# A LoRA weight kernel on one core: padding cleared by ScalarE, late blocks placed by DMAs, a threshold chain and three remainders moved

## The chip, the cores and the metric

The kernel runs on one core of a Trainium2 chip. The metric is device time in microseconds (us) of that core for one execution; lower is better. A core has TensorE (matrix products out of SBUF into the eight banks of PSUM), VectorE and ScalarE (element work on both memories), GpSimd, and SyncE, whose queue here issues the loads and stores that 16 DMA engines carry out. The engines run side by side and wait for each other by semaphores.

## The reference, cut to what matters

```python
# x: 64 x 32 x 512, weight: 512 x 512, lora_A: 64 x 512, lora_B: 512 x 64, weights: 16 x 32 x 32
lora_delta = lora_B @ lora_A * (32.0 / 64)
cb = codebook / max(abs(codebook))               # 64 levels, in the order given
scale = exp(scale_log)                           # one per row and group of 128 columns
normalized = (weight + lora_delta) / scale
thresholds = (cb[:-1] + cb[1:]) * 0.5
quantized = cb[searchsorted(thresholds, normalized, side='left')]
w = (quantized - normalized) + normalized
w_eff = w * scale + lora_delta
x = x + x @ w_eff.T
x = x + einsum('bct,bcd->bdt', x, weights[itok])  # one of 16 32 x 32 matrices per batch row
```

## The kernel before, in words

The 2048 rows of x are 16 groups of 128 rows (four batch rows each), loaded as eight pairs. The second step is made first: for every group, a 128 x 128 matrix `blocks` holds the four chosen 32 x 32 matrices (plus identity) on its diagonal. They come from one TensorE product, the **pick** (`halves` by the 0/1 matrix `chosen`), which VectorE transposes into `turned_pick`; copies place the four squares (q = 0 to 3) of the first eight groups ("first half"), and later those of the last eight ("late blocks"), into the cleared `blocks`. The **LoRA product** is four products of 128 x 512, from `lora_sb`, whose lower 64 rows are zero padding; ScalarE keeps them as `delta`.

The **z phase** makes z = x times blocks, turned, pair by pair: `make_z(p)` is eight TensorE tiles into two PSUM banks (three pairs of banks take turns). ScalarE rounds them to `z_hi` (`round_z`), TensorE subtracts `z_hi` from the banks by a product with the negative identity (`less_high`), and ScalarE copies the remainder to `z_lo` (`low_z`). A pair's banks are free for the pair three later once its `z_lo` is there.

Beside it VectorE makes the effective weight, plus identity, in four tiles u of 128 rows: `add_lora`, `normalize`, then eight thresholds, each worth a step, added up in `acc`; `make_fixed` and `add_identity` make the part that isn't quantized, `make_eff` writes `eff` in four pieces. For tile 0 each threshold is a comparison (`step_over`, L678) and an addition (L691) on VectorE alone (`add_plain`). For tiles 1 to 3 they are two chains of four: VectorE cuts (`cut_first`, `cut_link`), ScalarE adds the next step (`raise_links`), in turns. `turn(u)` transposes `eff` on TensorE, ScalarE rounds it to `m_hi`, VectorE makes the remainder `m_lo` (`low_m`).

Then 16 **products** of 128 x 512, four per tile, each of three passes of four: m_hi by z_lo, m_hi by z_hi, m_lo by z_hi. ScalarE copies each result to SBUF (`copy_out`), SyncE stores it; the last one is in two halves. The turn of the next tile stands inside the fourth product of a tile, ahead of its third pass.

Each engine works through its instructions in the order in which the program's text gives them; nothing else sets the order. SyncE's queue issues experts, LoRA, x0, w0, x1, x2, w1, x3, x4, w2, w3, x5 to x7.

Of the kernel before, what the change touches and what calls it, by code (L numbers as in the profile page):

```python
# [12 lines left out]
P = 128  # L13
# [19 lines left out]
N_OUT = OC * NB  # L33
WARM_UP = 5
HALF_RT = RT // 2
TURN0_AFTER = 6
CHAINS = 2
# [8 lines left out]
OUT_BANKS = (1, 6, 7, 2, 3, 4, 5)  # L46

def build(nc, x, tokens, weight, levels, lora, experts, out):  # L50
# [3 lines left out]
    with ExitStack() as ctx:  # L54
# [145 lines left out]
        def own_block(q, first):  # L200
            return blocks[q * C:(q + 1) * C, first:first + HALF_RT, q * C:(q + 1) * C
                          ].rearrange("p r (h d) -> p r h d", h=2)

        def turned_block(q, first):
            return turned_pick[q * C:(q + 1) * C, :, :, first:first + HALF_RT].rearrange("p d h r -> p r h d")

# [103 lines left out]
        def _(act):  # L310
# [25 lines left out]
            keep_delta(0)  # L336
            act.wait_ge(late_blocks_clear, 1)
# [15 lines left out]

            def raise_links(i):
                for chain in range(CHAINS):
                    s = chain * LINKS + i
# [13 lines left out]

            for p in range(PAIRS):
                round_z(p)
                if p >= 1:
                    low_z(p - 1)
                if p == TURN0_AFTER:
                    high_m(0)
            raise_links(1)
            copy_out(0)
            raise_links(2)
            low_z(PAIRS - 1)  # L380
            raise_links(3)
# [21 lines left out]
        def _(pe):  # L403
# [9 lines left out]

            def make_z(p):
                pe.wait_ge(x_in[p], 16)
# [4 lines left out]
                if p == PAIRS // 2:  # L420
                    pe.wait_ge(late_blocks_clear, 1)
                    pe.wait_ge(late_blocks_ready, PB)
# [37 lines left out]
            def product(n):  # L460
# [36 lines left out]
            pe.wait_ge(minus_ready, 1)  # L497
            for p in range(PAIRS):
                make_z(p)
                if p >= 1:  # L500
                    less_high(p - 1)
                if p == TURN0_AFTER:
# [9 lines left out]
        def _(dve):  # L512
# [51 lines left out]
            while s >= 1:  # L564
# [80 lines left out]
            def low_m(u):  # L645
# [34 lines left out]

            def add_plain(u):
                dve.wait_ge(normed[u], 1)
                stepped = [step_over(u, 0), step_over(u, 1)]
                make_fixed(u)
                need(stepped[0])
                a = run(V.scalar_tensor_tensor(acc[:], jump[:, 0], base[:, 0:1], norm[:, u], ALU.add, ALU.subtract))
                stepped.append(step_over(u, 2))
                add_identity(u)
                for s in range(1, SLOTS):
                    need(max(a, stepped[s]))  # L690
                    a = run(V.tensor_tensor(acc[:], acc[:], jump[:, s % 4], ALU.add))  # L691
                    if s + 2 < SLOTS:
                        stepped.append(step_over(u, s + 2))
                return a

# [20 lines left out]
            dve.wait_ge(slots_found, SLOTS)  # L716
            make_eff(0, add_plain(0))
# [40 lines left out]
```

## Time and profile before

| | |
|---|---|
| time, median of 3 runs | 80.66 us (79.92 to 80.94) |
| time of the profiled execution | 80.32 us |
| its span, first to last instruction | 78.5 us |
| busy: TensorE, VectorE, ScalarE | 73.3 (93%), 55.0 (70%), 48.2 (61%) |
| share of the chain that ended last: TensorE, ScalarE, VectorE | 86%, 6%, 3% |
| granted clock of TensorE, mean | 1.000 |

Times of rows are microseconds from the span's start. An instruction's duration covers its whole passage; the next of its engine can start up to a tenth of a microsecond or more before it ends, so a group of several shows what each one adds. TensorE's ends are modelled.

### The profile page before, as it was taken

To read this page: it belongs to the slowest core of one execution; us is meant where nothing else is said; L and a number is where in the kernel's file an instruction comes from. 1 tells how busy PE (TensorE), PEld (TensorE's weight loads), DVE (VectorE), ACT (ScalarE), POOL (GpSimd) and SP (SyncE) were. 2 spreads that over 40 slices of the span, in tenths; PEclk is the share of its full clock that TensorE was granted. 3 is DMA by queue.
4 is the path that set the end of the run, shared out by engine and by line. 5 is a ranking of instruction groups with operands and counts; after the bars stand their busy time and mean duration, and the time that the engine had idled before them with its cause. 6 is when DMAs were issued, how large, how long until landed. Compare 5 with 4: busy or idle time off the path is not lost.

```text
span 78.5 us, 1129 instructions
## 1 busy us (share of the span) xinstructions
PE 73.3 (93%) x384; PEld 60.5 (77%) x384; DVE 55.0 (70%) x157; ACT 48.2 (61%) x70; POOL 1.9 (2%) x9
## 2 busy tenths in 40 slices
PE   4899999599999999999999999999999999999960
PEld 4644469499999998888887888887888878888950
DVE  4897999999999926496999989999989511000000
ACT  1964779978888898999218695328882333320320
POOL 4500000000000000000000000000000000000000
PEclk9999999999999999999999999999999999999999
DMA  1599999990000000030330303330232032133041
GB/s 20 194 319 374 404 401 387 382 373 22 0 8 0 0 0 0 0 134 0 134 138 8 134 0 141 126 134 22 112 131 104 31 134 104 38 134 134 27 173 67
DMA packets 5526, 9.90 MB, mean 126 GB/s; under 512 B 656, under 2 KB 944, under 8 KB 5520
## 3 DMA queue, kind: packets, MB, share of 16 engines
q1 hardware_dynamic: 5328, 9.77, 33.9%
q10 hardware_dynamic: 192, 0.06, 0.3%
q8 instruction: 3, 0.05, 0.3%
q14 instruction: 3, 0.02, 0.1%
HBM read 5.63 MB, written 4.19 MB: 125 GB/s over the span
## 4 chain that ended last, share of the span: by engine, by line
PE 86%; ACT 6%; DVE 3%; issue 2%
PE ps L452 56%; PE ps L429 14%; PE ps L411 6%; PE ps L436 5%; ACT blocks L341 3%; PE ps L491 3%; PE ps L447 2%; ACT z_hi L346 1%; ACT delta L329 1%; DVE halves L529 1%; DVE halves L527 1%; ACT x_sb L399 0%; DVE chosen L533 0%; DVE lora_sb L530 0%; DVE chosen L528 0%
## 5 line engine op out<-in xcount | busy, mean ns | idle before, releaser
L452 PE MATMUL ps<-z_hi,m_lo 128*128 128x512 f32 (+1 forms) x68 | 17.6, 381 | 0.0
L452 PE MATMUL ps<-z_lo,m_hi 128*128 128x512 f32 (+1 forms) x68 | 17.4, 378 | 0.0
L452 PE MATMUL ps<-z_hi,m_hi 128*128 128x512 f32 (+1 forms) x68 | 17.4, 377 | 0.0
L369 ACT ACTIVATE x_sb<-ps 128x512 f32<-128x512 f32 x15 | 8.9, 593 | 13.4 <-PE ps L452 13.4
L429 PEld LDWEIGHTS ps<-blocks,x_sb 128*128 128x128 f32 x128 | 15.3, 192 | 0.9 <-issue 0.5
L429 PE MATMUL ps<-blocks,x_sb 128*128 128x128 f32 x128 | 15.4, 275 | 0.0
L662 DVE SCALAR_TENSOR_TENSOR kept<-norm,top,raised 128x512 f32<-128x512 f32 x18 | 12.7, 748 | 3.2 <-ACT raised L359 3.1
L452 PEld LDWEIGHTS ps<-z_lo,m_hi 128*128 128x128 f32 x68 | 12.2, 188 | 2.8 <-ACT m_hi L364 0.6
L452 PEld LDWEIGHTS ps<-z_hi,m_hi 128*128 128x128 f32 x68 | 12.4, 188 | 2.4
L452 PEld LDWEIGHTS ps<-z_hi,m_lo 128*128 128x128 f32 x68 | 12.1, 188 | 2.2
L359 ACT ACTIVATE raised<-kept,top_step 128x512 f32<-128x512 f32 x18 | 12.1, 716 | 1.1 <-DVE kept L662 1.0
L346 ACT ACTIVATE z_hi<-ps 128x1024 fp32r<-128x1024 f32 x8 | 8.1, 1026 | 2.3 <-PE ps L429 2.3
L350 ACT ACTIVATE z_lo<-ps 128x1024 fp32r<-128x1024 f32 x8 | 8.1, 1018 | 0.0
L436 PE MATMUL ps<-z_hi,minus_ident 128*128 128x512 f32 x16 | 5.6, 433 | 0.9 <-ACT z_hi L346 0.9
L647 DVE TENSOR_TENSOR m_lo<-ps,m_hi 128x512 fp32r<-128x512 f32 x4 | 2.8, 688 | 3.9 <-ACT m_hi L364 3.9
L364 ACT ACTIVATE m_hi<-ps 128x512 fp32r<-128x512 f32 x4 | 2.4, 600 | 5.0 <-PE ps L447 5.0
L411 PE MATMUL ps<-lora_sb 128*128 128x512 f32 x8 | 5.0, 786 | 0.0
L710 DVE SCALAR_TENSOR_TENSOR eff<-acc,scale,fixed 128x128 f32<-128x128 f32 x16 | 4.6, 347 | 0.5
L691 DVE TENSOR_TENSOR acc<-acc,jump 128x512 f32<-128x512 f32 x7 | 4.8, 684 | 0.0
L411 PEld LDWEIGHTS ps<-lora_sb 128*128 128x128 f32 x8 | 2.3, 282 | 3.3 <-issue 3.3
L678 DVE TENSOR_SCALAR jump<-norm,top,top_step 128x512 f32<-128x512 f32 x8 | 4.2, 541 | 0.1
L406 PE MATMUL ps<-one_w 128*128 128x128 f32 x10 | 2.5, 437 | 1.1 <-DVE one_w L525 1.1
(79 smaller groups left out, 57.4 us busy)
## 6 DMA issues: line engine op xcount, KB each, us to landing
x_sb<-in_x SPq DMA_DIRECT2D x8, 512.0 KB, 7.6
out<-x_sb SPq DMA_DIRECT2D x15, 256.0 KB, 2.4
w_sb<-in_weight SPq DMA_DIRECT2D x4, 256.0 KB, 7.2
lora_sb<-in_lora SPq DMA_DIRECT2D x1, 256.0 KB, 3.6
out<-x_sb SPq DMA_DIRECT2D x2, 128.0 KB, 1.9
halves<-in_experts SPq DMA_DIRECT2D x1, 64.0 KB, 2.0
levels_sb<-in_levels ACTq DMA_DIRECT2D x1, 40.0 KB, 1.9
tok_sb<-in_tokens ACTq DMA_DIRECT2D x1, 16.0 KB, 2.2
```

Of the source, the lines that this page charges most:

```text
L346: nc.scalar.activation(pair(z_hi, p), z_rows_in_psum(p), ACT.Copy).then_inc(z_hi_ready[p], 1)
L350: nc.scalar.activation(pair(z_lo, p), z_rows_in_psum(p), ACT.Copy).then_inc(z_lo_ready[p], 1)
L359: nc.scalar.activation(raised[:, chain], kept[:, chain], ACT.Identity, bias=top_step[:, s:s + 1]).then_inc(link_raised, 1)
L369: nc.scalar.activation(out_sb[:, n], out_bank(n), ACT.Copy).then_inc(out_copied, 1)
L411: nc.tensor.matmul(ps[:, LORA_BANKS[u]], lbt_sb[:, u * P:(u + 1) * P], la_sb, start=True, stop=True).then_inc(lora_ready, 1)
L429: last = nc.tensor.matmul(z_bank(r)[:, g], x_sb[:, r, g * P:(g + 1) * P], blocks[:, r], start=(g == 0), stop=False, skip_group_check=True)
L436: last = nc.tensor.matmul(z_bank(r), minus_ident[:], z_hi[:, :, r * P:(r + 1) * P], start=False, stop=True, skip_group_check=True)
L452: made = nc.tensor.matmul(dst, mm[:, u, g * P:(g + 1) * P], zz[:, g, n_cols], start=first and g == 0, stop=last and g == G - 1)
L662: made = V.scalar_tensor_tensor(kept[:, chain], norm[:, u], top[:, s:s + 1], raised[:, chain], ALU.is_gt, ALU.mult)
L678: return run(V.tensor_scalar(jump[:, s % 4], norm[:, u], top[:, s:s + 1], top_step[:, s:s + 1], ALU.is_gt, ALU.mult))
L691: a = run(V.tensor_tensor(acc[:], acc[:], jump[:, s % 4], ALU.add))
L710: V.scalar_tensor_tensor(eff[:, u % 2, group], acc[:, group], scale[:, u, g:g + 1], fixed[:, u, group], ALU.mult, ALU.add).then_inc(eff_re ...
```

## The change

Five things are altered. Clearing the padding of `lora_sb` goes from VectorE to ScalarE, ahead of ScalarE's clearing of `blocks`. The four copies of late blocks on ScalarE become four DMAs of SyncE's queue, between the loads of x3 and x4, behind waits for the cleared late blocks and for `pick_turned`; `turned_pick` is laid out as group, half, column, so that a square's row of 32 numbers lies together. Thresholds 0 to 3 of tile 0 become a chain with ScalarE, whose three raises stand between the copies of the first pairs. The remainders `z_lo` of pairs 5, 6 and 7 are subtracted by VectorE within tile 1, without `less_high` and without ScalarE's copy. And the turn of tile 0 moves from behind pair 6 into the last pair, between its two groups; the warm-up of TensorE has six products instead of five.

```diff
-WARM_UP = 5
+WARM_UP = 6
+DVE_LOW = (5, 6, 7)
...
-        turned_pick = sb("turned_pick", [P, HD, 2, RT])
+        turned_pick = sb("turned_pick", [P, RT, 2, HD])
...
             load_x(3)
+            sp.wait_ge(late_blocks_clear, 1)
+            sp.wait_ge(pick_turned, 1)
+            for q in range(PB):
+                sp.dma_start(own_block(q, HALF_RT), turned_block(q, HALF_RT)).then_inc(late_blocks_ready, 16)
             load_x(4)
...
+            nc.scalar.activation(lora_sb[R:].rearrange("p (o n) -> p o n", n=P),
+                                 ident[R:].rearrange("p (o n) -> p o n", o=1).broadcast_to([P - R, (T + O) // P, P]),
+                                 ACT.Copy, scale=0.0).then_inc(lora_padded, 1)
             clear_blocks(0).then_inc(blocks_clear, 1)
...
-            for q in range(PB):
-                nc.scalar.activation(own_block(q, HALF_RT), turned_block(q, HALF_RT), ACT.Copy
-                                     ).then_inc(late_blocks_ready, 1)
...
-            for p in range(PAIRS):
+            for p in range(PAIRS - 1):
                 make_z(p)
-                if p >= 1:
+                if p >= 1 and p - 1 not in DVE_LOW:
                     less_high(p - 1)
-                if p == TURN0_AFTER:
-                    turn(0)
-            product(0)
-            less_high(PAIRS - 1)
-            for n in range(1, N_OUT - 1):
+            make_z(PAIRS - 1, between=lambda: turn(0))
+            for n in range(N_OUT - 1):
                 product(n)
...
-            V.memset(lora_sb[R:], 0.0).then_inc(lora_padded, 1)
...
-                    V.transpose(turned_pick[:].rearrange("p d h r -> p (d h r)"), ps[:, PICK_BANK]
-                                ).then_inc(pick_turned, 1)
+                    V.transpose(turned_pick[:].rearrange("p r h d -> p d h r"), ps[:, PICK_BANK].rearrange(
+                        "p (d h r) -> p d h r", h=2, r=RT)).then_inc(pick_turned, 1)
...
+            def low_z(p):
+                dve.wait_ge(z_hi_ready[p], 1)
+                V.tensor_tensor(pair(z_lo, p), z_rows_in_psum(p), pair(z_hi, p).bitcast(F32), ALU.subtract
+                                ).then_inc(z_lo_ready[p], 1)
...
                 start_chains(u)
+                if u == 1:
+                    low_z(DVE_LOW[0])
                 low_m(u - 1)
                 make_fixed(u)
                 cut_links(u, 1)
+                if u == 1:
+                    low_z(DVE_LOW[1])
                 add_identity(u)
                 cut_links(u, 2)
+                if u == 1:
+                    low_z(DVE_LOW[2])
```

TensorE at the end of the z phase, from pair 6 on, before: L429 is `make_z`, L436 `less_high`, L447 `turn`, L452 the products.

```order
L429 MATMUL ps<-blocks,x_sb 128x128 x8
L436 MATMUL ps<-z_hi,minus_ident 128x512 x2
L447 MATMUL ps<-ident,eff 128x128 x4
L429 MATMUL ps<-blocks,x_sb 128x128 x8
L436 MATMUL ps<-z_hi,minus_ident 128x512 x2
L452 MATMUL ps<-z_lo,m_hi 128x512 x4
L452 MATMUL ps<-z_hi,m_hi 128x512 x4
L452 MATMUL ps<-z_hi,m_lo 128x512 x4
L436 MATMUL ps<-z_hi,minus_ident 128x512 x2
```

The same place on TensorE in the changed kernel; L442 is `make_z`, L449 `less_high`, L460 `turn`, L465 the products.

```order
L449 MATMUL ps<-z_hi,minus_ident 128x512 x2
L442 MATMUL ps<-blocks,x_sb 128x128 x12
L460 MATMUL ps<-ident,eff 128x128 x4
L442 MATMUL ps<-blocks,x_sb 128x128 x4
L465 MATMUL ps<-z_lo,m_hi 128x512 x4
L465 MATMUL ps<-z_hi,m_hi 128x512 x4
L465 MATMUL ps<-z_hi,m_lo 128x512 x4
```

Three subtractions are gone, and the turn stands between the two groups of the last pair (the twelve tiles are pair 6 and the first group of pair 7).

VectorE in tile 1, before, from `start_chains` to `make_eff`:

```order
L655 TENSOR_SCALAR kept<-norm,top,top_step 128x512 x2
L647 TENSOR_TENSOR m_lo<-ps,m_hi 128x512
L638 SCALAR_TENSOR_TENSOR fixed<-delta,w_sb 128x512
L662 SCALAR_TENSOR_TENSOR kept<-norm,top,raised 128x512 x2
L643 TENSOR_TENSOR fixed<-fixed,ident 128x128
L662 SCALAR_TENSOR_TENSOR kept<-norm,top,raised 128x512 x4
L698 SCALAR_TENSOR_TENSOR acc<-kept,base,norm 128x512
L700 TENSOR_TENSOR acc<-acc,kept 128x512
L710 SCALAR_TENSOR_TENSOR eff<-acc,scale,fixed 128x128 x4
```

The same stretch of VectorE in the changed kernel:

```order
L672 TENSOR_SCALAR kept<-norm,top,top_step 128x512 x2
L665 TENSOR_TENSOR z_lo<-ps,z_hi 128x2x4x128
L659 TENSOR_TENSOR m_lo<-ps,m_hi 128x512
L650 SCALAR_TENSOR_TENSOR fixed<-delta,w_sb 128x512
L679 SCALAR_TENSOR_TENSOR kept<-norm,top,raised 128x512 x2
L665 TENSOR_TENSOR z_lo<-ps,z_hi 128x2x4x128
L655 TENSOR_TENSOR fixed<-fixed,ident 128x128
L679 SCALAR_TENSOR_TENSOR kept<-norm,top,raised 128x512 x2
L665 TENSOR_TENSOR z_lo<-ps,z_hi 128x2x4x128
L679 SCALAR_TENSOR_TENSOR kept<-norm,top,raised 128x512 x2
L723 SCALAR_TENSOR_TENSOR acc<-kept,base,norm 128x512
L725 TENSOR_TENSOR acc<-acc,kept 128x512
```

Three remainders of 1024 elements stand between the steps of tile 1, the first ahead of `low_m(0)`.

## Rows read from the trace of the kernel before

**Rows 1.** Chain that ended last, in order of time: start us, us, what.

```profile
6.15 4.82 PE ps L411 x8
...
11.62 0.66 ACT blocks L341
...
16.16 1.78 PE ps L429 x16
17.95 0.47 PE ps L436 x2
...
30.12 2.73 PE ps L452 x12
...
40.60 0.44 PE ps L447 x4
```

**Rows 2.** Timeline, TensorE's weight loads: start, us, instruction, [idle before, until].

```profile
7.66 0.34 PEld L411 LDWEIGHTS ps<-lora_sb 128*128 128x128 f32 x1 [0.52 <-issue]
...
9.51 0.19 PEld L411 LDWEIGHTS ps<-lora_sb 128*128 128x128 f32 x1 [0.24 <-issue]
```

**Rows 3.** Timeline, first 7 us, VectorE and TensorE.

```profile
1.06 2.50 PE L406 MATMUL ps<-one_w 128*128 128x128 f32 x10 [1.06 <-DVE one_w L525]
...
2.74 0.91 DVE L530 MEMSET lora_sb<- 64x1024 f32 x1 [0.16 <-issue]
...
3.68 0.28 DVE L533 TENSOR_TENSOR chosen<-tok_sb,kind_no 32x128 f32<-32x128 int32 x1
...
4.11 2.05 PE L491 MATMUL ps<-halves,chosen 128*128 128x512 f32 x2 [0.55 <-DVE chosen L533]
...
6.19 0.72 DVE L576 STREAM_TRANSPOSE turned_pick<-ps 128x512 f32<-128x512 f32 x1 [0.48 <-PE ps L491]
```

**Rows 4.** Timeline of VectorE, tiles 0 to 2.

```profile
18.27 0.54 DVE L678 TENSOR_SCALAR jump<-norm,top,top_step 128x512 f32<-128x512 f32 x1
...
19.33 0.54 DVE L678 TENSOR_SCALAR jump<-norm,top,top_step 128x512 f32<-128x512 f32 x1
...
25.56 0.68 DVE L625 TENSOR_TENSOR wg<-w_sb,delta 128x512 f32<-128x512 f32 x1
...
29.45 0.69 DVE L647 TENSOR_TENSOR m_lo<-ps,m_hi 128x512 fp32r<-128x512 f32 x1 [1.44 <-ACT m_hi L364]
...
32.42 1.42 DVE L662 SCALAR_TENSOR_TENSOR kept<-norm,top,raised 128x512 f32<-128x512 f32 x2 [1.67 <-ACT raised L359]
...
36.26 1.42 DVE L662 SCALAR_TENSOR_TENSOR kept<-norm,top,raised 128x512 f32<-128x512 f32 x2 [0.72 <-ACT raised L359]
...
40.26 0.68 DVE L625 TENSOR_TENSOR wg<-w_sb,delta 128x512 f32<-128x512 f32 x1
...
51.12 0.68 DVE L625 TENSOR_TENSOR wg<-w_sb,delta 128x512 f32<-128x512 f32 x1
```

**Rows 5.** Timeline of ScalarE, z phase and the first raises of tile 1.

```profile
17.98 1.03 ACT L346 ACTIVATE z_hi<-ps 128x1024 fp32r<-128x1024 f32 x1 [0.76 <-PE ps L429]
18.90 1.02 ACT L350 ACTIVATE z_lo<-ps 128x1024 fp32r<-128x1024 f32 x1
...
31.66 1.34 ACT L359 ACTIVATE raised<-kept,top_step 128x512 f32<-128x512 f32 x2
```

**Rows 6.** DMA: rate per slice, queues (q10 is ScalarE's), issues; x_sb's issues and landing.

```profile
GB/s 20 194 319 374 404 401 387 382 373 22 0 8 0 0 0 0 0 134 0 134 138 8 134 0 141 126 134 22 112 131 104 31 134 104 38 134 134 27 173 67
...
q1 hardware_dynamic: 5328, 9.77, 33.9%
q10 hardware_dynamic: 192, 0.06, 0.3%
...
tok_sb<-in_tokens ACTq DMA_DIRECT2D x1, 16.0 KB, 2.2
...
L216 SPq DMA_DIRECT2D x_sb<-in_x x8: 434/516/637, 1.8 to 7.9; - x8
...
DMA to landing us min/median/max: 1.9/2.5/11.1
```

More of the change, by code:

```diff
@@ L33 @@
 N_OUT = OC * NB
-WARM_UP = 5
+WARM_UP = 6
 HALF_RT = RT // 2
-TURN0_AFTER = 6
 CHAINS = 2
@@ L200, in own_block @@
         def own_block(q, first):
-            return blocks[q * C:(q + 1) * C, first:first + HALF_RT, q * C:(q + 1) * C
-                          ].rearrange("p r (h d) -> p r h d", h=2)
+            return blocks[q * C:(q + 1) * C, first:first + HALF_RT, q * C:(q + 1) * C]
         def turned_block(q, first):
-            return turned_pick[q * C:(q + 1) * C, :, :, first:first + HALF_RT].rearrange("p d h r -> p r h d")
+            return turned_pick[q * C:(q + 1) * C, first:first + HALF_RT].rearrange("p r h d -> p r (h d)")
         turn_bank = ps[:, TURN_BANK].rearrange("p (g o) -> p g o", g=G)
@@ L336, in _ @@
             keep_delta(0)
-            act.wait_ge(late_blocks_clear, 1)
             for u in range(1, OC):
                 keep_delta(u)
-            for q in range(PB):
-                nc.scalar.activation(own_block(q, HALF_RT), turned_block(q, HALF_RT), ACT.Copy
-                                     ).then_inc(late_blocks_ready, 1)
             def round_z(p):
@@ L352, in _, with raise_links @@
             links = [0]
-            def raise_links(i):
-                for chain in range(CHAINS):
+            def raise_links(i, chains=range(CHAINS)):
+                for chain in chains:
                     s = chain * LINKS + i
@@ L369, in copy_out @@
                 nc.scalar.activation(out_sb[:, n], out_bank(n), ACT.Copy).then_inc(out_copied, 1)
-            for p in range(PAIRS):
-                round_z(p)
-                if p >= 1:
-                    low_z(p - 1)
-                if p == TURN0_AFTER:
-                    high_m(0)
+            round_z(0)
+            round_z(1)
+            low_z(0)
+            raise_links(1, (0,))
+            round_z(2)
+            low_z(1)
+            raise_links(2, (0,))
+            round_z(3)
+            low_z(2)
+            raise_links(3, (0,))
+            round_z(4)
+            low_z(3)
+            round_z(5)
+            low_z(4)
+            round_z(6)
+            high_m(0)
+            round_z(7)
             raise_links(1)
+            raise_links(2)
             copy_out(0)
-            raise_links(2)
-            low_z(PAIRS - 1)
             raise_links(3)
@@ L412, in lora, with make_z @@
                                  ).then_inc(lora_ready, 1)
-            def make_z(p):
+            def make_z(p, between=None):
                 pe.wait_ge(x_in[p], 16)
@@ L421, in make_z @@
                     pe.wait_ge(late_blocks_clear, 1)
-                    pe.wait_ge(late_blocks_ready, PB)
+                    pe.wait_ge(late_blocks_ready, 16 * PB)
                 if p == Z_SLOTS - 1:
@@ L427, in make_z @@
                 for r in (2 * p, 2 * p + 1):
+                    if r == 2 * p + 1 and between:
+                        between()
                     for g in range(G):
@@ L466, in product @@
                     pe.wait_ge(out_copied, n - len(OUT_BANKS) + 1)
+                if u == 0 and b == NB - 1:
+                    for p in DVE_LOW:
+                        pe.wait_ge(z_lo_ready[p], 1)
                 if u == 0:
@@ L497, in _ @@
             pe.wait_ge(minus_ready, 1)
-            for p in range(PAIRS):
+            for p in range(PAIRS - 1):
                 make_z(p)
-                if p >= 1:
+                if p >= 1 and p - 1 not in DVE_LOW:
                     less_high(p - 1)
-                if p == TURN0_AFTER:
-                    turn(0)
-            product(0)
-            less_high(PAIRS - 1)
-            for n in range(1, N_OUT - 1):
+            make_z(PAIRS - 1, between=lambda: turn(0))
+            for n in range(N_OUT - 1):
                 product(n)
@@ L679, in step_over, with add_half_chained @@
                                            ALU.is_gt, ALU.mult))
-            def add_plain(u):
+            def add_half_chained(u):
                 dve.wait_ge(normed[u], 1)
-                stepped = [step_over(u, 0), step_over(u, 1)]
+                cut_first(u, 0)
+                four = step_over(u, 4)
+                five = step_over(u, 5)
                 make_fixed(u)
-                need(stepped[0])
+                need(four)
                 a = run(V.scalar_tensor_tensor(acc[:], jump[:, 0], base[:, 0:1], norm[:, u], ALU.add, ALU.subtract))
-                stepped.append(step_over(u, 2))
+                cut_link(u, 0, 1)
+                need(max(a, five))
+                a = run(V.tensor_tensor(acc[:], acc[:], jump[:, 1], ALU.add))
+                six = step_over(u, 6)
                 add_identity(u)
[L689 to L694, printed above, removed]
+                seven = step_over(u, 7)
+                cut_link(u, 0, 2)
+                need(max(a, six))
+                a = run(V.tensor_tensor(acc[:], acc[:], jump[:, 2], ALU.add))
+                need(max(a, seven))
+                a = run(V.tensor_tensor(acc[:], acc[:], jump[:, 3], ALU.add))
+                kept_all = cut_link(u, 0, 3)
+                need(max(a, kept_all))
+                return run(V.tensor_tensor(acc[:], acc[:], kept[:, 0], ALU.add))
             def add_chains(u, kept_all):
@@ L716, in _ @@
             dve.wait_ge(slots_found, SLOTS)
-            make_eff(0, add_plain(0))
+            make_eff(0, add_half_chained(0))
             for u in range(1, OC):
```

## Prediction

> **What bounds the kernel now.** I read the chain in order of time first, then the timelines of TensorE, VectorE and ScalarE up to the second turn, then the DMA queues. The profiled execution took 80.32 us, its span 78.5 us, so 1.82 us lie around it; the median of the runs is 80.66 us. All differences below are made against 78.5 and 80.32.
>
> The chain [rows 1] runs on TensorE nearly everywhere. The reader is to see four pieces: the four LoRA products (from 6.15, 4.82 us), ScalarE's four late copies into blocks (from 11.62), the z phase in steps of 1.78 us (eight products of a pair) and 0.47 us (taking z_hi off), and products of 2.73 us with a turn of 0.44 us. The second turn, turn(1), ends at 40.60 + 0.44 = 41.04. What follows, 37.46 us, is untouched TensorE work. So the question is: **when does turn(1) end in the changed kernel?** Two lanes meet there: TensorE's own work, and VectorE's, which must have eff(1) ready. Before, eff(1) was complete at 40.26, where VectorE starts tile 2 [rows 4]; both lanes were already nearly level.
>
> **The start.** VectorE's clearing of the LoRA padding (from 2.74, 0.91 us) goes; the comparison that makes `chosen` ran right behind it at 3.68 [rows 3]. The tokens were issued at 0.74 and take 2.2 us [rows 6], so it can run at about 2.95 and end at 3.2. TensorE is then still warming up: ten warm pieces from 1.06 end at 3.56 as modelled [rows 3], one more product adds two of about 0.21 us to the last start. The pick can start at about 3.7 instead of 4.11: **0.4 us** (0.1 if the tokens are late, 0.5 at best), and with it the transposition, VectorE's long chain of small steps, and eff(0). The padding goes to ScalarE, ahead of its two clearings of blocks, all three of 1024 elements; a pass of that size takes it 1.03 us [rows 5]. From 3.3 on, the padding ends at 4.3, before the LoRA products need it at about 5.6, and the clearings end at 6.3, before the transposition does at 6.5. So it costs nothing; were the pick earlier still, up to 1 us of it would show.
>
> VectorE's transposition (0.72 us) now writes with a step of 32 numbers, and the copies behind it read without one. The nearest rows: ScalarE's strided copy of 256 elements on 32 partitions took 0.66 us [rows 1], its raise of 512 elements only 0.67 [rows 5], so a stride can cost about 1 ns an element: up to +0.5 us on the transposition of 512, and some of that back on VectorE's two copies of 256. I take zero for the pair, with -0.2 to +0.4. The Trainium skill (SBUF — State Buffer, "Door 1: The DMA port swizzle") says that an access which crosses to a new 16-byte line pays a penalty; by it the transposition pays and the copies gain, and the sum would be some 0.3 us later; no row here shows a strided write.
>
> **TensorE's rate at the start.** The weight loads of the LoRA products come every 0.52 + 0.34 = 0.86 us at 7.66, and every 0.24 + 0.19 = 0.43 at 9.51 [rows 2]: the lower and the upper of the clock's two levels, 1.2 and 2.4 GHz. (The granted clock reads 1.000 in every stretch, so the spacing is the witness.) Eight pieces in 4.82 us make 3.2 slow ones, so the rise is near 8.9. Ahead of it TensorE had sat idle for 0.55 us before the pick [rows 3]; that gap nearly closes. If the rise stays at 8.9, 0.4 us more at half rate saves 0.2 us, and the z phase starts at 10.75 instead of 10.97; if it comes as the LoRA products begin (5.75), they take 8 x 0.43 = 3.44 us and it starts at 9.2. No row tells which; I take 9.9.
>
> **The z phase on TensorE.** The late copies leave ScalarE, so z_hi(0) no longer waits for them (four of 0.66 us); the idle stretch this made is gone. Work from there to product(0): 8 x 1.78 + 5 x 0.47 (three of the eight subtractions are gone, 1.4 us) + 0.44 = 17.03. ScalarE gets three raises of tile 0 (half of 1.34 us each) in between; a z_hi every 0.92 us and a z_lo likewise [rows 5] plus a raise make 2.5 us a pair against TensorE's 2.25, and each raise waits for VectorE's cut with z_hi, z_lo and so the bank for the next pair queued behind it. I take 0.4 us (0 to 0.9). m_hi(0) hides behind the second half of the last pair. Product(0) at 9.9 + 17.4 = 27.3, then three products and two thirds, 10.0, and turn 0.44: TensorE's lane ends at **37.8** (37.1 to 39.1).
>
> **VectorE's lane.** In tile 0 a comparison and its addition take 19.33 - 18.27 = 1.06 us [rows 4]. Three such pairs go (3.18), three cuts come (1.42 for two: 0.67 to 0.71 each, 2.1): -1.1. eff(0) ends at 25.56 - 0.4 - 1.1 = 24.05. Tile 1 took 40.26 - 25.56 = 14.70, of it 1.44 + 1.67 + 0.72 = 3.83 idle [rows 4], so 10.87 of work; tile 2 took 51.12 - 40.26 = 10.86 with less waiting, so 10.5 is possible. Added: three remainders of 1024 elements out of PSUM. m_lo of 512 took 0.69, twice that is 1.38; ScalarE's copy of that shape 1.03. I take 1.2 each, nearest to m_lo's kind less one start: 3.6 (3.1 to 4.1). The three waits vanish only because the added work fills them: cut 1 of tile 1 falls at about 24.05 + 4.8 = 28.9, and ScalarE has made z_hi(7) by 28.3 and raised both chains by 29.6, near enough. Tile 1: 14.2 (13.6 to 15.0). eff(1) ends at 38.25, and the last of the four pieces of turn(1) 0.25 later: **38.5** (37.6 to 39.7).
>
> VectorE's lane is the later one: TensorE would save 3.2 us and waits about 0.7 of them inside product(3). Gain 41.04 - 38.5 = 2.5. Afterwards TensorE needs 11.36 us per tile, VectorE 10.86: no further loss. Time 80.32 - 2.5 = **77.8 us**.
>
> **The DMAs.** SP now waits for the transposition (6.5) and then issues four placements, 0.5 us each like the loads, ahead of x4, w2, w3 and x5 to x7: x4 is issued at about 9.1 instead of 5.0. Queued ahead of the wait are 2.9 MB (x0 to x3 of 512 KB, w0, w1 and LoRA of 256, experts). The first five slices of the rate (1.96 us each, to 9.8 us) bring 1311 x 1.96 = 2.57 MB [rows 6], and at some 400 GB/s the rest lasts to 10.7, so the wait opens no gap. 1024 packets of 128 bytes are added, 64 per DMA engine. Scalar's queue: 192 packets (0.06 MB) took 0.3% of 16 x 78.5 us, or 20 ns each; the big queue 33.9% for 5328, or 80 ns each [rows 6]. So 1.3 to 5.1 us of queue time; I take 1.3, the row of small packets being the nearer. x7, issued at 7.9 and landed 11.1 later at 19.0 [rows 6], comes at 20.3 to 24.1; it is needed after seven pairs and five subtractions (14.8) and the 0.4, at 9.9 + 15.2 = 25.1. The blocks, sent behind the 10.7, land at about 13 to 17; they are needed after four pairs and three subtractions, at 9.9 + 8.5 = 18.4. Hidden. The Trainium skill (DMA: Bandwidth & Descriptors, "Specifications") says that under 512 bytes the engine reads, modifies and writes. No row shows what that costs between places in SBUF.
>
> **Rivals.**
> Slow placement (slower than before): each added packet is a serial round trip. For x7 to hold turn(1) beyond 41.04 it must land after 28.3 (the last pair, turn(0), product(0) to turn(1)'s end take 1.78 + 0.44 + 10.0 + 0.44 = 12.7), that is 9.3 us late or 145 ns a packet; at 160 ns, twice the price in the big queue, it is 10.2 us, turn(1) ends at 41.9 and the time is 81.2. Against it: 20 ns for small packets. The read-modify-write of the Trainium skill (the same section) would lie in this direction; it gives no price.
> Late z phase: the clock rises no earlier (start at 10.75) and the handshake costs 0.9. Turn(0) ends 16.1 + 0.9 after that, at 27.8, and m_hi is there 0.7 later. VectorE, which waits for it with m_lo(0), has 10.6 of tile 1's 14.2 us still ahead (all but sum, scaling, two comparisons and one remainder): eff(1) at 39.1, turn(1) at 39.3, gain 1.7, time 78.6. For it: ScalarE's 2.5 against 2.25; against it: VectorE's cuts come early enough by the sum.
> More than forecast (VectorE no longer the later lane): start 0.5 earlier, remainders at 1.03, tile 1 at 13.6, clock early: eff(1) at 37.35, turn(1) 37.5, gain 3.5, time 76.8. TensorE's lane must then end by 37.5 as well, which needs the clock's rise near 5.75.
> No gain (the change doesn't do what it says) would need the removed subtractions to come back as waits of TensorE's for VectorE in full; by the sum 0.7 us come back. It is counted with the late z phase.
>
> **How the numbers follow.** Forecast 0.62 (77.2 to 78.8), more 0.15, late z phase 0.16, slow placement 0.07. The range runs from 76.5, a little under the second case, to 79.2, past the third; above it only the slow placement is left. The runs of one kernel here differ by 1 us, so 2% (1.6 us, 79.05) is what can be told: forecast and gain count as faster, half of the late z phase (its worse bounds, and no gain) as the same, with part of the rest. 0.80, 0.14, 0.06.
>
> **What would show it.** Right: the pick starting near 3.7; no ScalarE copies into blocks after the LoRA products; VectorE without idle time between the transposition and eff(1) near 38.2, and a TensorE wait on eff inside product(3), not in the z phase. Wrong: TensorE waiting at pair 4 or 7 for a DMA; ScalarE waiting over 0.5 us for cuts while TensorE idles; remainders far from 1.2 us; a transposition over 1.2 us.

## The result, and the profile after

The changed kernel takes **78.12 us**, median of four runs (78.00 to 78.15), against 80.66 before: a ratio of 0.9693 [0.9638, 0.9748]. The profiled execution took 78.11, its span 76.3, so the same 1.8 us lie around it.

The chain of work that ended last, kernel after (start us, us, what), answers to [rows 1]:

```profile
17.28 0.67 DVE kept L679
...
17.97 0.72 ACT raised L360
18.70 0.91 ACT z_hi L347
19.61 0.92 ACT z_lo L351
...
20.66 2.02 PE ps L442 x16
...
27.43 1.03 ACT z_hi L347
28.45 0.62 ACT raised L360
...
29.10 1.41 DVE kept L679 x2
30.51 1.14 DVE z_lo L665
...
37.15 0.36 DVE eff L735
...
37.64 1.03 PE ps L460 x4
```

Before, ScalarE's late copies stood here and then TensorE alone. Now the chain changes engine: a cut of VectorE's in tile 0 releases ScalarE's raise, behind which z_hi and z_lo are queued, and TensorE waits for that z_lo. From the last pair it goes through z_hi(7) and the raise behind it on ScalarE to VectorE's cut at 29.10, and from there on it is VectorE's tile 1, with the remainders in it, up to `eff`. Turn(1) ends at 37.64 + 1.03 = 38.67, against 41.04: 2.37 us earlier. The span is 2.2 shorter.

Timeline, TensorE's weight loads of the LoRA products, kernel after, as [rows 2]:

```profile
5.49 0.34 PEld L422 LDWEIGHTS ps<-lora_sb 128*128 128x128 f32 x1 [0.38 <-issue]
...
6.66 0.19 PEld L422 LDWEIGHTS ps<-lora_sb 128*128 128x128 f32 x1 [0.24 <-issue]
```

From about 6.1 on a load comes every 0.43 us; before, the spacing stayed at 0.86 until about 8.8. (The granted clock reads 1.000 in all profiled executions here; only the spacing shows the two levels, 1.2 and 2.4 GHz.)

Timeline, VectorE and TensorE, kernel after; [rows 3] and [rows 4]:

```profile
2.95 0.28 DVE L545 TENSOR_TENSOR chosen<-tok_sb,kind_no 32x128 f32<-32x128 int32 x1 [0.37 <-DMA tok_sb<-in_tokens]
...
3.78 1.92 PE L507 MATMUL ps<-halves,chosen 128*128 128x512 f32 x2
...
5.73 1.06 DVE L588 STREAM_TRANSPOSE turned_pick<-ps 128x512 f32<-128x512 f32 x1 [0.72 <-PE ps L507]
6.90 0.59 DVE L593 COPY blocks<-turned_pick 32x256 f32<-32x256 f32 x2
...
9.23 0.94 PE L442 MATMUL ps<-blocks,x_sb 128*128 128x128 f32 x7
...
14.56 0.55 DVE L672 TENSOR_SCALAR kept<-norm,top,top_step 128x512 f32<-128x512 f32 x1
...
24.23 0.69 DVE L637 TENSOR_TENSOR wg<-w_sb,delta 128x512 f32<-128x512 f32 x1
...
26.59 1.22 DVE L665 TENSOR_TENSOR z_lo<-ps,z_hi 128x1024 fp32r<-128x1024 f32 x1
...
38.20 0.68 DVE L637 TENSOR_TENSOR wg<-w_sb,delta 128x512 f32<-128x512 f32 x1
```

The comparison for `chosen` waits only for the tokens, and the pick follows the warm-up without a gap. The z phase begins at 9.23 (10.80 in the same view before; the prediction's 10.97 is the chain's count of that start). Tile 0 is done at 24.23, tile 1 at 38.20; between them the timeline shows no wait of VectorE's above 0.2 us (the largest ahead of the cut at 29.10).

Timelines of ScalarE and of TensorE, kernel after, as [rows 5]:

```profile
17.97 0.72 ACT L360 ACTIVATE raised<-kept,top_step 128x512 f32<-128x512 f32 x1 [0.29 <-DVE kept L679]
...
20.66 2.02 PE L442 MATMUL ps<-blocks,x_sb 128*128 128x128 f32 x16 [0.27 <-ACT z_lo L351]
...
27.23 0.94 PE L465 MATMUL ps<-z_lo,m_hi 128*128 128x512 f32 x3
...
36.41 1.07 PE L465 MATMUL ps<-z_hi,m_hi 128*128 128x512 f32 x4
37.64 1.03 PE L460 MATMUL ps<-ident,eff 128*128 128x128 f32 x4 [0.16 <-DVE eff L735]
```

ScalarE's raises wait for cuts, and TensorE pays for it. At the second turn TensorE is early: its passes come every 0.9 us, so it would have turned at 37.3, and the turn, 0.44 long when nothing is missing, takes 1.03 because the pieces of `eff` come one by one.

DMA view, kernel after, as [rows 6]:

```profile
GB/s 8 197 311 380 402 338 272 381 389 322 29 9 0 0 0 0 0 137 137 137 9 142 0 102 171 38 102 137 0 137 137 40 98 137 9 137 137 55 151 69
...
q1 hardware_dynamic: 6416, 9.90, 36.9%
```

There are 1088 packets more, and the rate dips to 272 GB/s in one slice, but TensorE waits for no DMA. By these shares the added packets took (0.369 x 16 x 76.3 - 0.339 x 16 x 78.5) / 1088 = 23 ns each.

### The profile page after: what moved, and what is told of

Read it like the earlier page. It is cut to its first block, busy times and chain, and to the rows that moved or that the text cites. A ratio compares the mean times of both kernels' runs of the same rounds, so it can differ in the third digit from the quotient of the medians.

```text
span 76.3 us, 1123 instructions
## 1 busy us (share of the span) xinstructions
PE 72.1 (94%) x380; PEld 59.1 (77%) x380; DVE 56.4 (74%) x156; ACT 45.5 (60%) x67; POOL 1.9 (3%) x9
## 4 chain that ended last, share of the span: by engine, by line
PE 62%; DVE 26%; ACT 6%; issue 1%; DVEq 0%
PE ps L465 45%; PE ps L442 8%; DVE kept L679 6%; PE ps L417 4%; PE ps L460 3%; DVE z_lo L665 3%; ACT z_hi L347 3%; PE ps L507 2%; DVE match L628 2%; ACT raised L360 2%; DVE turned_pick L588 1%; ACT z_lo L351 1%; DVE jump L695 1%; DVE tree L579 1%; DVE acc L725 1%
## 5 line engine op out<-in xcount | busy, mean ns | idle before, releaser
L465 PE MATMUL ps<-z_hi,m_lo 128*128 128x512 f32 (+1 forms) x68 | 17.8, 383 | 0.0
L465 PE MATMUL ps<-z_lo,m_hi 128*128 128x512 f32 (+1 forms) x68 | 17.5, 380 | 0.0
L465 PE MATMUL ps<-z_hi,m_hi 128*128 128x512 f32 (+1 forms) x68 | 17.4, 377 | 0.0
L442 PEld LDWEIGHTS ps<-blocks,x_sb 128*128 128x128 f32 x128 | 15.1, 192 | 2.0 <-issue 1.8
L360 ACT ACTIVATE raised<-kept,top_step 128x512 f32<-128x512 f32 x21 | 14.4, 720 | 2.9 <-DVE kept L679 2.7
L442 PE MATMUL ps<-blocks,x_sb 128*128 128x128 f32 x128 | 15.7, 277 | 0.3 <-ACT z_lo L351 0.3
L679 DVE SCALAR_TENSOR_TENSOR kept<-norm,top,raised 128x512 f32<-128x512 f32 x21 | 14.9, 747 | 0.8 <-ACT raised L360 0.7
L465 PEld LDWEIGHTS ps<-z_lo,m_hi 128*128 128x128 f32 x68 | 12.1, 188 | 2.7 <-ACT m_hi L365 0.6
L465 PEld LDWEIGHTS ps<-z_hi,m_hi 128*128 128x128 f32 x68 | 12.4, 188 | 2.4
L465 PEld LDWEIGHTS ps<-z_hi,m_lo 128*128 128x128 f32 x68 | 12.1, 189 | 2.4 <-DVE m_lo L659 0.3
L351 ACT ACTIVATE z_lo<-ps 128x1024 fp32r<-128x1024 f32 x5 | 5.1, 1027 | 0.0
L422 PE MATMUL ps<-lora_sb 128*128 128x512 f32 x8 | 3.9, 632 | 0.0
L672 DVE TENSOR_SCALAR kept<-norm,top,top_step 128x512 f32<-128x512 f32 x7 | 3.6, 545 | 0.2
L665 DVE TENSOR_TENSOR z_lo<-ps,z_hi 128x1024 fp32r<-128x1024 f32 x3 | 3.7, 1219 | 0.0
L449 PE MATMUL ps<-z_hi,minus_ident 128*128 128x512 f32 x10 | 3.6, 438 | 0.0
```

What stands on the lines that cost most here:

```text
L351: nc.scalar.activation(pair(z_lo, p), z_rows_in_psum(p), ACT.Copy).then_inc(z_lo_ready[p], 1)
L360: nc.scalar.activation(raised[:, chain], kept[:, chain], ACT.Identity, bias=top_step[:, s:s + 1]).then_inc(link_raised, 1)
L422: nc.tensor.matmul(ps[:, LORA_BANKS[u]], lbt_sb[:, u * P:(u + 1) * P], la_sb, start=True, stop=True).then_inc(lora_ready, 1)
L449: last = nc.tensor.matmul(z_bank(r), minus_ident[:], z_hi[:, :, r * P:(r + 1) * P], start=False, stop=True, skip_group_check=True)
L465: made = nc.tensor.matmul(dst, mm[:, u, g * P:(g + 1) * P], zz[:, g, n_cols], start=first and g == 0, stop=last and g == G - 1)
L665: V.tensor_tensor(pair(z_lo, p), z_rows_in_psum(p), pair(z_hi, p).bitcast(F32), ALU.subtract).then_inc(z_lo_ready[p], 1)
```

## The experiments

**The theory**: the start buys most of the gain (through TensorE's earlier clock), the late copies some more, and what is left is set by VectorE's lane up to eff(1). **Rivals**: the chain or the remainders buy it; the DMA placement itself buys it or hides a cost; TensorE's lane sets the time. Each ratio is to the kernel before, run beside it on the same chip; most of the intervals reach above 0.98 and so leave open whether the gain over the kernel before is 2%. The kernel before varies by 1.5 us from run to run, so small differences are read from the medians and, better, from the traces.

**1. plain0**: thresholds of tile 0 as before.

```diff
...
-            raise_links(1, (0,))
...
-            raise_links(2, (0,))
...
-            raise_links(3, (0,))
...
-            make_eff(0, add_half_chained(0))
+            make_eff(0, add_plain(0))
```

> Tile 0 by eight comparisons and eight additions on VectorE again; ScalarE's three raises of tile 0 go. VectorE's lane sets turn(1): tile 0 takes 1.06 us more there, eff(1) 39.2, time 79.1 (78.8 to 79.4). Rival, TensorE's lane sets it: ScalarE loses three raises, TensorE's stalls in the z phase (about 0.9 us) go, time 77.3 to 78.1.

Measured: 78.91 us (78.38 to 78.98), ratio 0.9866 [0.9774, 0.9958]. eff(1) is complete at 39.06 instead of 38.20 and turn(1) ends 0.86 later, while TensorE takes only 26.74 - 9.57 = 17.17 us from the z phase's start to product(0), nearly without a stall: it is VectorE that is late. TensorE's timeline of plain0:

```profile
38.51 1.02 PE L457 MATMUL ps<-ident,eff 128*128 128x128 f32 x4 [0.55 <-DVE eff L724]
```

Tile 0 takes 1.05 us more on VectorE; 0.18 of it comes back in tile 1, where the cut that followed ScalarE's raise at 29.10 no longer waits.

**2. low56 and low_none**: the remainder of pair 7 goes back to TensorE and ScalarE; then all three do.

```diff
...
-DVE_LOW = (5, 6, 7)
+DVE_LOW = (5, 6)
...
+            if 7 not in DVE_LOW:
+                low_z(7)
...
+            product(0)
+            if 7 not in DVE_LOW:
+                less_high(7)
...
```

(low_none has `DVE_LOW = ()`, and `low_z` and `less_high` of pairs 5 and 6 back in their old places.)

> Only pairs 5 and 6 have their remainder on VectorE; pair 7 is subtracted by TensorE after product(0) and copied by ScalarE. VectorE's lane: 1.14 us less there, 0.47 more on TensorE, the lanes meet at turn(1) near 38.25, time 77.7 (77.5 to 77.9). Rival, TensorE's lane: 0.47 us more, 78.6.

> No remainder on VectorE, all eight subtracted by TensorE and copied by ScalarE. VectorE's lane is then 3.4 us shorter and waits; TensorE's, 0.9 us earlier before, is 1.41 longer: turn(1) at about 39.2, time 78.6 (78.4 to 79.0). Rival, TensorE's lane set the time all along: 1.4 us more, 79.5.

Measured: low56 77.70 us (77.39 to 77.71), ratio 0.9736 [0.9655, 0.9817], a little faster than the change, as expected (25.36 us from add_lora(0) to the end of turn(1), against 25.64). low_none 78.17 (77.97 to 78.23), ratio 0.9786 [0.9702, 0.9869], where 78.6 was expected: a miss. TensorE's timeline of low_none:

```profile
8.64 3.73 PE L448 MATMUL ps<-blocks,x_sb 128*128 128x128 f32 x32
...
20.37 2.02 PE L448 MATMUL ps<-blocks,x_sb 128*128 128x128 f32 x16 [0.28 <-ACT z_lo L351]
...
27.83 0.39 PE L471 MATMUL ps<-z_lo,m_hi 128*128 128x512 f32 x1
```

The z phase began 0.6 earlier than in the changed kernel, though nothing ahead of it differs: the clock rose at about 4.9 in this execution. From there to product(0) it took 27.83 - 8.64 = 19.19 us. VectorE, without the remainders, waits instead:

```profile
27.34 0.69 DVE L670 TENSOR_TENSOR m_lo<-ps,m_hi 128x512 fp32r<-128x512 f32 x1 [0.95 <-ACT m_hi L365]
30.14 1.42 DVE L690 SCALAR_TENSOR_TENSOR kept<-norm,top,raised 128x512 f32<-128x512 f32 x2 [1.52 <-ACT raised L360]
...
34.36 1.42 DVE L690 SCALAR_TENSOR_TENSOR kept<-norm,top,raised 128x512 f32<-128x512 f32 x2 [1.25 <-ACT raised L360]
```

What follows: the three remainders moved VectorE's waits (3.72 us) into work (3 x 1.22) and changed the median by 0.05. Counted from the same point, add_lora(0) to the end of turn(1), they help by half a microsecond: 38.90 - 12.73 = 26.17 without, 38.67 - 13.03 = 25.64 with.

**3. late_act**: the late blocks are copied by ScalarE again, out of the new layout.

```diff
...
-            for q in range(PB):
-                sp.dma_start(own_block(q, HALF_RT), turned_block(q, HALF_RT)).then_inc(late_blocks_ready, 16)
...
+            act.wait_ge(late_blocks_clear, 1)
...
+            for q in range(PB):
+                nc.scalar.activation(own_block(q, HALF_RT), turned_block(q, HALF_RT), ACT.Copy
+                                     ).then_inc(late_blocks_ready, 1)
...
```

> The late blocks copied by ScalarE again, four copies behind delta, no placement DMAs. VectorE's lane sets turn(1): z_hi(0) moves from 11.2 to about 11.8 and TensorE has 0.9 us to spare, so 78.1 to 78.3. Rival, TensorE's lane: its delay shows, 78.6 to 79.0.

Measured: 78.04 us (77.89 to 78.11), ratio 0.9773 [0.969, 0.9855]; turn(1) ends at 38.66. The DMA placement itself is worth nothing here.

**4. late_act_old**: the same, with the old layout of `turned_pick` as well.

```diff
...
-        turned_pick = sb("turned_pick", [P, RT, 2, HD])
+        turned_pick = sb("turned_pick", [P, HD, 2, RT])
...
```

> The late blocks copied by ScalarE again and the layout of turned_pick as before. The transposition takes 0.72 again, VectorE's lane starts 0.2 us earlier; the late copies take 0.66 each again, z_hi(0) waits until 12.7 and TensorE's first subtraction until 13.8, 1.1 us later, of which it has 0.9 to spare: 78.1 to 78.3. Rival, the late copies' place decides whatever the layout: 78.8.

Measured: 78.43 us (78.26 to 78.60), ratio 0.977 [0.969, 0.985], between the expected 78.1 to 78.3 and the rival's 78.8: TensorE waits 0.89 us ahead of its first subtraction again, VectorE then 0.54 for a raise in tile 1, and turn(1) ends at 39.18, 0.52 later than in late_act. Groups by line of late_act (duration ns min/median/max, first and last start):

```profile
L343 ACT ACTIVATE blocks<-turned_pick x4: 412/414/417, 9.9 to 11.2; 32x256 f32<-32x256 f32 x4
...
L589 DVE STREAM_TRANSPOSE turned_pick<-ps x1: 1068/1068/1068, 5.7 to 5.7; 128x512 f32<-128x512 f32 x1
```

and the same groups of late_act_old:

```profile
L344 ACT ACTIVATE blocks<-turned_pick x4: 654/656/661, 10.3 to 12.3; 32x256 f32<-32x256 f32 x4
...
L590 DVE STREAM_TRANSPOSE turned_pick<-ps x1: 716/716/716, 5.7 to 5.7; 128x512 f32<-128x512 f32 x1
```

The layout is a trade: the transposition pays 0.35 us, each copy out of `turned_pick` gets cheaper by 0.24 on ScalarE and 0.08 on VectorE. With it ScalarE's four late copies last 1.73 in all (2.70 before), short enough to hide behind the second pair's products. This is why taking them off ScalarE altogether adds nothing.

**5. start_only**: the kernel before with two edits alone, the padding on ScalarE and six warm-up products.

```diff
...
-WARM_UP = 5
+WARM_UP = 6
...
+            nc.scalar.activation(lora_sb[R:].rearrange("p (o n) -> p o n", n=P),
+                                 ident[R:].rearrange("p (o n) -> p o n", o=1).broadcast_to([P - R, (T + O) // P, P]),
+                                 ACT.Copy, scale=0.0).then_inc(lora_padded, 1)
...
-            V.memset(lora_sb[R:], 0.0).then_inc(lora_padded, 1)
```

> The kernel before with two edits alone: the padding on ScalarE and six warm-up products. If the earlier rise of TensorE's clock is what the change brings, the z phase starts near 9.2 instead of 10.97; the first z_hi still waits for the late copies, which end 1.7 us earlier, and so does turn(1): gain 1.7, 78.5 (78.2 to 79.0). Rival, only the pick's earlier start counts, on VectorE's lane: gain 0.4 to 0.5, 79.3 beside the 79.74 of before on that chip.

Measured: 79.01 us (78.69 to 79.32), ratio 0.9815 [0.9741, 0.9888]: 1.7 of the 2.5 us. TensorE's timeline of start_only:

```profile
9.25 3.73 PE L432 MATMUL ps<-blocks,x_sb 128*128 128x128 f32 x32
13.87 0.73 PE L439 MATMUL ps<-z_hi,minus_ident 128*128 128x512 f32 x2 [0.89 <-ACT z_hi L349]
```

The wait for the late copies is still there (0.89; 0.90 before), and the whole z phase has slid forward with its start: 9.25 against 10.80. The same two places in the kernel before:

```profile
10.80 3.73 PE L429 MATMUL ps<-blocks,x_sb 128*128 128x128 f32 x32
15.43 0.73 PE L436 MATMUL ps<-z_hi,minus_ident 128*128 128x512 f32 x2 [0.90 <-ACT z_hi L346]
```

The two edits were not taken apart. With the sixth product and the padding back on VectorE (pad_dve, below) the z phase starts at 9.90; with the padding on ScalarE and three products (warm3) at 10.58.

**6. pad_dve**: the padding back on VectorE, the rest as changed.

```diff
...
-            nc.scalar.activation(lora_sb[R:].rearrange("p (o n) -> p o n", n=P),
-                                 ident[R:].rearrange("p (o n) -> p o n", o=1).broadcast_to([P - R, (T + O) // P, P]),
-                                 ACT.Copy, scale=0.0).then_inc(lora_padded, 1)
...
+            V.memset(lora_sb[R:], 0.0).then_inc(lora_padded, 1)
```

> The changed kernel with the padding on VectorE again. VectorE's lane: comparison at 3.7, pick 0.3 to 0.45 us later, eff(1) and turn(1) likewise, 78.5. Rival, the start does not count while TensorE has time to spare: 78.1.

Measured: 78.53 us (78.51 to 78.55), ratio 0.9745 [0.9682, 0.9807]. The transposition starts at 6.19 instead of 5.73, and turn(1) ends at 39.12 instead of 38.67: VectorE's start is passed on to the end one for one. From add_lora(0) to the end of turn(1) it takes 25.64, as in the changed kernel.

**7. warm3**: three warm-up products.

```diff
-WARM_UP = 6
+WARM_UP = 3
```

> The changed kernel with three warm-up products: they end near 2.4, TensorE idles to the pick, which no longer queues behind them and starts at 3.3. If unbroken work from the start brings the rise of the clock, it comes later than the 5.0 to 6.7 of the runs so far (8.5 or so) and the z phase starts at 10 or later; TensorE's lane then ends near 38.6, time 78.1 to 78.6. Rival, the rise does not depend on the gap: z phase still near 9, VectorE's lane 0.45 us earlier, 77.7.

Measured: 78.37 us, with executions at 78.85, 78.80, 77.94 and 77.92; ratio 0.9707 [0.9624, 0.9791]. The timeline of TensorE and its weight loads in the profiled one (78.85):

```profile
3.37 2.05 PE L507 MATMUL ps<-halves,chosen 128*128 128x512 f32 x2 [0.67 <-DVE chosen L545]
...
8.86 0.19 PEld L422 LDWEIGHTS ps<-lora_sb 128*128 128x128 f32 x1 [0.51 <-issue]
```

With the gap ahead of the pick back (0.67, before 0.55), the clock rises at about 8.8 as before. Two executions were 0.9 shorter; they have no trace, so whether the clock rose earlier in them stays open.

**8. pool_fixed**: GpSimd, idle by then, makes `fixed` and its identity for tile 1, to shorten VectorE's lane by about 0.9 us.

```diff
...
+            nc.gpsimd.tensor_tensor(fixed[:, 1], delta[:, 1], delta[:, 1], ALU.add).then_inc(pool_doubled, 1)
...
+            nc.gpsimd.tensor_tensor(fixed[:, 1], fixed[:, 1], w_sb[:, 1], ALU.add).then_inc(pool_doubled, 1)
...
+            nc.gpsimd.tensor_tensor(own, own, ident[:], ALU.add).then_inc(pool_fixed, 1)
...
-                make_fixed(u)
+                if u != 1:
+                    make_fixed(u)
...
```

> The changed kernel with fixed and its identity of tile 1 on GpSimd, done before VectorE needs them: 0.8 us less on VectorE's lane. If that lane sets turn(1): it ends at 37.85, TensorE arrives at 37.3, time 77.3 (77.2 to 77.5). Rival, TensorE's lane sets it: 78.1.

Measured: 79.93 us (79.71 to 80.05), ratio 0.9903 [0.9873, 0.9933], 1.8 slower than the changed kernel. The expectation failed; the timelines of GpSimd and VectorE say why:

```profile
10.61 1.09 POOL L305 TENSOR_TENSOR fixed<-delta 128x512 f32<-128x512 f32 x1 [7.57 <-ACT delta L348]
11.77 1.28 POOL L307 TENSOR_TENSOR fixed<-fixed,w_sb 128x512 f32<-128x512 f32 x1
...
10.68 1.04 DVE L630 SCALAR_TENSOR_TENSOR scale<-e_p,e_2k 128x16 f32<-128x16 f32 x1
11.65 0.24 DVE L632 TENSOR_SCALAR slot_step<-step,few 128x64 f32<-128x64 f32 x1
...
11.97 1.16 DVE L636 SCALAR_TENSOR_TENSOR step_up<-tree,slot_step 128x64 f32<-128x64 f32 x1
13.06 0.21 DVE L637 SCALAR_TENSOR_TENSOR match<-tree,slot_step 128x64 f32<-128x64 f32 x1
...
31.09 1.41 DVE L692 SCALAR_TENSOR_TENSOR kept<-norm,top,raised 128x512 f32<-128x512 f32 x2 [0.68 <-ACT raised L373]
```

Two small instructions of VectorE, 0.17 and 0.18 long in the changed kernel, stretch to 1.04 and 1.16 and end as GpSimd's pass ends. Both read two tiles; the instruction between them, with one tile and a scalar (0.24), is not touched, and L637, which starts between two passes, takes its 0.21. The Trainium skill (SBUF — State Buffer, "SBUF: two separate sides") says that GpSimd and a VectorE instruction with two inputs from SBUF exclude each other for a whole instruction; the trace agrees. VectorE starts tile 0 at 15.05 instead of 13.03, 2.02 later (0.87 and 0.98 of it from these two, 0.19 from a third pass of GpSimd's), finishes eff(1) 1.8 later, and the time grows by 1.8: a third case, in another place, where VectorE's lane carries over to the end.

The last line shows a second reason why the expectation failed. `fixed` is gone from VectorE ahead of this cut, but VectorE only waits there, 0.68 us, for ScalarE's raise, which stands behind z_hi(7). The cut comes 31.09 - 15.05 = 16.04 us after add_lora(0), as in the changed kernel (29.10 - 13.03 = 16.07). From add_lora(0) to the end of turn(1) it takes 40.47 - 15.05 = 25.42, so past the hold the edit won 0.22 us, not 0.8.

**9. start_late**: without the tile 0 chain and without the remainders; what is left is the start, the DMA placement with its layout, and turn(0) inside the last pair.

```diff
...
-DVE_LOW = (5, 6, 7)
+DVE_LOW = ()
...
-            raise_links(1, (0,))
...
-            make_eff(0, add_half_chained(0))
+            make_eff(0, add_plain(0))
...
```

> The changed kernel without two of its parts: tile 0 plain again and no remainder on VectorE. Left are the start (padding, warm-up), the placement by DMAs and the turn inside the last pair. TensorE's lane sets the end: from the first subtraction at 12.7 it works without a gap, 25.6 us to the end of turn(1) as in the kernel before, so 38.3 (eff(0) at 25.3 may cost it 0.3): 77.6 to 78.0, no later than the whole change. Rival, the two parts are worth what they save on their lanes (1.1 us in tile 0, 1.4 us of subtractions): 79.0 or more.

Measured: **77.28 us** (77.08 to 77.99, six runs), ratio 0.9656 [0.9588, 0.9725], below the expected 77.6 to 78.0. TensorE's timeline:

```profile
8.52 3.73 PE L445 MATMUL ps<-blocks,x_sb 128*128 128x128 f32 x32
...
26.51 1.07 PE L468 MATMUL ps<-z_lo,m_hi 128*128 128x512 f32 x4
...
36.99 0.65 PE L463 MATMUL ps<-ident,eff 128*128 128x128 f32 x4
```

From the start of the z phase to product(0) TensorE takes 26.51 - 8.52 = 17.99 us without a stall, with seven subtractions in it. The changed kernel takes 27.23 - 9.23 = 18.00 with five, low_none 19.19 with seven. So the chain of tile 0 costs TensorE 1.20 us of stalls where VectorE makes no remainders (0.83 where it does: 17.17 in plain0, 18.00 in the changed kernel), and the remainders give back about what two subtractions take (0.55 each from start to start). The two parts nearly cancel. From add_lora(0) to the end of turn(1) the four combinations take 25.64 (both), 26.17 (the chain alone, low_none), 26.51 (the remainders alone, plain0) and 25.31 (neither, start_late): each part alone costs time, and the other takes most of it back.

How much faster this version is must be read with care: this is its fastest execution, and the clock rose at about 4.1 in it (the two pieces of the pick start 0.58 us apart, 0.85 in the changed kernel), so that add_lora(0) began at 12.33, 0.70 ahead of the changed kernel's. From there to the end of turn(1) it takes 37.64 - 12.33 = 25.31, the changed kernel 25.64; from the first subtraction 37.64 - 12.01 = 25.63, the 25.6 that was expected. By these two executions 0.3 us are owed to the edit and the rest to the earlier rise; how the 0.8 between the medians divides is not shown, since the other executions have no trace. The slowest of its six runs equals the changed kernel's fastest, and the two were not timed side by side.

**10. start_late5**: the same with the remainder of pair 5 alone on VectorE.

```diff
-DVE_LOW = ()
+DVE_LOW = (5,)
```

> As start_late, with the one remainder of pair 5 on VectorE. TensorE's lane is 0.47 us shorter, VectorE's has about 1 us to spare for 1.14: turn(1) at 37.9 to 38.2, 77.3 to 77.7. Rival, VectorE's lane is already full: 78.2.

Measured: 78.06 us (77.53 to 78.23), ratio 0.9725 [0.966, 0.9789], a miss, near the rival's 78.2. TensorE's timeline:

```profile
29.35 1.19 PE L468 MATMUL ps<-z_hi,m_lo 128*128 128x512 f32 x4 [0.59 <-DVE m_lo L667]
```

The remainder stands ahead of m_lo(0) in VectorE's order. With tile 0 on VectorE alone there is no slack there, and product(0) waits 0.59 us for m_lo.

**11. placed_twice**: a second set of placements into a spare tile, awaited like the first.

```diff
...
+            for q in range(PB):
+                sp.dma_start(spare[q * C:(q + 1) * C], turned_block(q, HALF_RT)).then_inc(late_blocks_ready, 16)
...
-                    pe.wait_ge(late_blocks_ready, 16 * PB)
+                    pe.wait_ge(late_blocks_ready, 32 * PB)
```

> The changed kernel with every placement made a second time into a spare tile, eight DMAs in place of four ahead of x4. If they are hidden, as by the sum (x4 issued near 12, x7 landed near 23, needed after 24): 78.1. Rival, they are near the path: x7 or the blocks come late by 1 to 2.7 us, TensorE waits at pair 4 or 7, and time rises to 78.6 or more.

Measured: 78.07 us (78.05 to 78.10), ratio 0.9731 [0.9654, 0.9809]. DMA view and SyncE's timeline:

```profile
q1 hardware_dynamic: 6608, 10.03, 38.1%
...
9.57 2.51 SPq L232 DMA_DIRECT2D spare<-turned_pick  x4
12.12 0.91 SPq L216 DMA_DIRECT2D x_sb<-in_x  x1
```

The spare tile lies in one piece, so only 192 packets were added; what doubled is SyncE's time for issuing (2.5 us). x4 was issued at 12.12 instead of 9.59, the rate fell to 107 GB/s in one slice, and the time did not move. The slack of the loads is at least 2.5 us; that many more small packets would be free is not shown.

## Why the prediction was right, point by point

**The forecast case came** (77.8 forecast, 78.12 measured): VectorE's lane sets the time and TensorE waits for `eff` inside product(3). plain0 (+0.86 on VectorE, +0.8 in the time), pad_dve (+0.46, +0.4) and pool_fixed (+1.8, +1.8) show that a delay of this lane reaches the end; turn(1) ended at 38.67, forecast 38.5. A saving does not always: ahead of the cut at 29.10 VectorE is level with ScalarE's raise (pool_fixed). Behind turn(1) 37.63 us were left, not the 37.46 that the prediction called untouched: about 0.1 of it is the pass for m_lo(1), which starts at 41.31, as VectorE ends m_lo(1) (40.57 + 0.68), and takes 1.03 us to the next pass where 0.91 is usual.

**The start** was forecast to give VectorE 0.4 us (the pick, 3.78 for 3.7) and gave 0.27 (14.56 against 14.83). The pair of transposition and copies, taken as zero, is the mis-sized term: the transposition started 0.46 earlier but took 1.06 instead of 0.72, inside the bound of +0.5, and VectorE's two copies gave 0.17 back (0.59 instead of 0.76), in sum +0.17. The rule of the Trainium skill on 16-byte lines (SBUF — State Buffer, "Door 1: The DMA port swizzle"), weighed there at +0.3, had the direction right.

**The clock**: the prediction took a middle value between two moments of the rise; it came near the early end (9.23, bound 9.2), which no row could have told. In start_only this was worth more than the 0.4 us of the pick: it is most of the 1.7 there.

**TensorE's z phase** was mis-sized the other way: 18.0 us to product(0) instead of 17.4. Its 17.03 of work held; the handshake with ScalarE cost 0.97, not 0.4 (upper bound 0.9), so TensorE waited in the z phase too, not only inside product(3). The two errors cancelled, and product(0) came at 27.23 (27.3). That is more than luck, because the two hang together. In six traces with the chain and the first two remainders (the changed kernel, late_act, placed_twice, low56, pad_dve, pool_fixed) product(0) comes 14.18 to 14.20 us after add_lora(0), although the z phase starts anywhere from 3.58 to 5.29 us ahead of add_lora(0). There the end of the z phase hangs on VectorE's cuts in tile 0, on the path from 17.28 to 20.66 that the chain of work shows, and a z phase that starts earlier only waits longer. The prediction added up TensorE's lane from its own start and a fixed allowance, as if it did not hang on VectorE's. So in the changed kernel an earlier rise of the clock buys nothing more once it no longer moves add_lora(0) (placed_twice: add_lora(0) at 13.01, z phase from 8.93, 78.07 us); a late one still costs (warm3: z phase from 10.58, product(0) 15.24 after add_lora(0)). Without waiting for `eff`, TensorE would have ended turn(1) at 37.3 + 0.44, the forecast 37.8.

**VectorE's tiles**: tile 0 was 1.06 us shorter (1.1). Tile 1 took 38.20 - 24.23 = 13.97 (14.2): the remainders cost 1.22, or 1.14 where they follow closely (1.2), and filled the waits.

**The DMAs** were hidden; an added packet cost 23 ns (20). The slow placement did not occur, and placed_twice shows a slack of at least 2.5 us.

**What the prediction did not see** is how its terms add up. It counted the chain, the remainders and the late copies as gains of one lane or the other. They are exchanges between lanes: the chain takes 1.06 from VectorE and adds 0.83 to 1.20 to TensorE's z phase; the remainders relieve TensorE and cost VectorE 3.66; a DMA placement is worth nothing once the copies are cheap. By start_late, the start and the late copies, with the turn inside the last pair, reach at least the changed kernel's time without the other two.

## What to carry to other kernels

When two lanes are nearly level, an edit that moves work from one to the other is worth only what the other lane has free at that place: measure from a common event (here add_lora(0)) to the meeting point for each lane, and try every part alone and together. An idle engine is no free helper if its work holds up the small steps of a busy one, as GpSimd's passes did here. Time saved ahead of the clock's rise can go with several times its own length, when it closes a gap in TensorE's early work: in start_only 0.33 us at the pick went with 1.55 at the z phase.

## What the runs showed of the hardware that was not expected

- The clock's rise is not fixed by the program. Kernels with the same instructions up to that point had it, in their profiled executions, at about 4.1 (start_late), 4.9 (low_none), 6.1 (the changed kernel), 6.8 (plain0) and 7.1 us (pool_fixed), each with TensorE at work from 1.06 up to the pick without a gap; with a gap of 0.55 to 0.67 ahead of the pick it came at about 8.8 (before, warm3). The moments are estimates from the spacing of TensorE's pieces, 0.86 us at the lower level and 0.43 at the upper. What fixes the moment stays open.
- A GpSimd pass of 128x512 (1.09 and 1.28 us, in pool_fixed) held small two-tile instructions of VectorE to its end. The profile books the hold as busy time of VectorE (1.04 instead of 0.17), not as a wait.
